# Counting a graph's edges in 25 spans of 50 destinations, straight into the attention's layout, with the feature rounds behind them

**Profiler page.** One profiled execution on the slowest core, in us unless ns is written; L12 is line 12 of the kernel. 1 busy time (PEld: TensorE's weight loads), 2 busy tenths in 40 slices (PEclk: granted clock), 3 DMA queues, 4 the chain that ended last, 5 costly groups with the idle time before them and its releaser, 6 DMA issues.

```text
span 1980.7 us, 24631 instructions
## 1 busy us (share of the span) xinstructions
PE 1841.1 (93%) x8438; PEld 1157.9 (58%) x8439; DVE 746.3 (38%) x1757; ACT 403.9 (20%) x1065; POOL 131.6 (7%) x170
## 2 busy tenths in 40 slices
PE   7999999999899999599997999999999999699895
PEld 4555566567533334366666965555579579455563
DVE  3212222497788989511114401151111124522121
ACT  2341210024312222111002422000221211212121
POOL 0000000000000000111114100000000000022221
PEclk9999999999999999699998999999999999799898
DMA  6003100000000101545555211010010013546575
GB/s 186 0 1 133 38 0 1 21 0 1 21 31 31 49 25 42 199 144 189 185 189 159 77 48 47 2 48 0 1 48 1 0 63 94 206 106 155 160 183 133
DMA packets 53756, 149.59 MB, mean 76 GB/s; under 512 B 9394, under 2 KB 20038, under 8 KB 53157
## 3 DMA queue, kind: packets, MB, share of 16 engines
q1 hardware_dynamic: 34101, 88.97, 13.0%
q0 software_dynamic: 12032, 37.59, 7.8%
q10 hardware_dynamic: 7536, 21.85, 3.1%
HBM read 117.92 MB, written 37.83 MB: 79 GB/s over the span
## 4 chain that ended last, share of the span: by engine, by line
PE 82%; DVE 8%; DMA 4%; issue 2%; DVEq 2%; ACT 1%; POOL 0%; ACTq 0%; SPq 0%; POOLq 0%
PE PS L691 24%; PE PS L1020 10%; PE PS L701 8%; PE PS L840 5%; PE PS L1130 5%; PE PS L1150 4%; PE PS L762 4%; PE PS L1102 4%; DVE WRA L1779 3%; PE PS L1088 3%; PE PS L1061 3%; PE PS L929 2%; DMA WS<-in_fW 2%; PE PS L938 2%; DVE WRB L1779 2%
## 5 line engine op out<-in xcount | busy, mean ns | idle before, releaser
L691 PE MATMUL PS<-WS,XT 128*125 128x384 f32 x960 | 313.8, 489 | 1.4 <-issue 1.4
L691 PEld LDWEIGHTS PS<-WS,XT 128*125 128x125 f32 x960 | 180.6, 189 | 129.7 <-issue 3.9
L1020 PE MATMUL PS<-WS,XGT 128*128 x600 | 199.5, 490 | 0.0
L1020 PEld LDWEIGHTS PS<-WS,XGT 128*128 128x128 f32 x600 | 113.1, 192 | 74.5 <-issue 2.2
L701 PE MATMUL PS<-XT,WS 128*128 128x416 f32 (+1 forms) x432 | 151.2, 512 | 0.0
L1779 DVE SCALAR_TENSOR_TENSOR WRA<-RB,U,AT 125x500 f32<-125x500 f32 (+1 forms) x240 | 140.0, 647 | 8.5 <-ACT AT L1255 6.6
L1913 DVE TENSOR_TENSOR YS<-PS,EBB 128x768 f32<-128x768 f32 x48 | 46.0, 958 | 245.6 <-PE PS L1020 191.2
L701 PEld LDWEIGHTS PS<-XT,WS 128*128 128x128 f32 x432 | 81.6, 189 | 69.2 <-issue 69.2
L1130 PE MATMUL PS<-WS,XGT 128*128 x288 | 105.0, 518 | 11.6 <-DMA WS<-in_fW 10.5
L929 PE MATMUL PS<-WRA,F 125*64 125x500 f32 (+1 forms) x480 | 100.0, 535 | 10.0 <-DVE WRA L1779 9.5
L584 POOL DMA_INDIRECT XG<-xn_rows,IDX x53 | 52.1, 982 | 761.7 <-DVEq L1874 642.1
(11 more groups left out here) (313 smaller groups left out, 2234.8 us busy)
## 6 DMA issues: line engine op xcount, KB each, us to landing
WS<-in_ewT SPq DMA_DIRECT2D x8, 2304.0 KB, 10.4
WS<-in_fW SPq DMA_DIRECT2D x16, 1152.0 KB, 8.3
WS<-in_w SPq DMA_DIRECT2D x5, 2304.0 KB, 9.5
expert_rows<-YS ACTq DMA_DIRECT2D x25, 384.0 KB
xn_rows<-XN ACTq DMA_DIRECT2D x20, 336.0 KB
RB<-expert_rows SPq DMA_DIRECT2D x12, 488.3 KB
WS<-in_wp SPq DMA_DIRECT2D x2, 2304.0 KB
WS<-in_W SPq DMA_DIRECT2D x2, 2304.0 KB, 8.2
```

The costliest lines, as they stand in the source:

```text
L691: last = nc.tensor.matmul(ps[0:T, 0:HC], lhsT[:, k, t * T:(t + 1) * T], w[:, k, b * HC:(b + 1) * HC], start=(k == 0), stop=(k == KC - 1))
L1020: last = nc.tensor.matmul(PS[:, 4 + 2 * a + b, 0:HC], XGT[:, a, k, :], WS[:, bass.ds(slot, 1), k * C + b * HC:k * C + (b + 1) * HC].rearra ...
```

**Starting point.**

| | before |
|---|---|
| median of 3 runs | 1987.79 us (1981.37 to 1990.49) |
| span of the profiled execution | 1980.7 us |
| PE busy | 1841.1 us (93%) |
| DVE busy | 746.3 us (38%) |
| ACT busy | 403.9 us (20%) |
| counting stage in the trace, first feature round to first weighted matmul | 375.0 to 525.6 us |
| tiles counted (pairs of one-hots) | 192 |
| PE, mean of one counting matmul, 416 columns | 340 ns |

**Computes.**

```python
ft = einsum('nhd,od->nho', hv, W)                 # 12 heads of 64
e = leaky_relu(a1[src] + a2[dst], 0.2)
w = exp(e - segment_max(e, dst)[dst])
alpha = w / max(segment_sum(w, dst)[dst], 1e-16)
agg = segment_sum(alpha[:, :, None] * ft[src], dst)
out = relu((agg + res).reshape(n, 768))
...
# the inputs:
src = randint(20000, 0, 1250)
dst = sort(minimum((1250 * uniform(20000) ** 2.0).astype(int32), 9999))
```

**Patch.** The destinations are counted in 25 windows of 50. The one-hot of the source becomes 128 wide, over the source's place in its block of 125; the other becomes 500 wide, over 50 destinations times 10 blocks of sources. One matmul of 500 columns a tile gives, with sources on the partitions, what AT holds, and ScalarE writes it to AT with its axes exchanged. There are no AROW and no transposes. A turn is three tiles, with three slots, at least two turns a window; four PSUM banks take the windows in rotation. All 20 feature rounds stand behind the last window. VectorE waits for the last window alone, not for the feature rounds, before it makes weighted matrices, and the loads of RB wait for neither.

```diff
-SLOTS = 6
+MAGIC = float(3 << 22)
+WD = 50
+NW = N // WD
+KW = WD * NT
+WB = 4
+SLOTS = 3
...
-            if u == 2:
-                sp.wait_ge(tr_emptied, len(TRR))
...
-        pool.wait_ge(pe_filled, J.filled(J.at[f"proj0_{NT - 1}"] + 1))
-        nc.gpsimd.iota(iota_i, pattern=[[1, N]], base=0, channel_multiplier=0).then_inc(consts, 1)
+        nc.gpsimd.iota(iok_i, pattern=[[1, KW]], base=0, channel_multiplier=0).then_inc(consts, 1)
...
-        for g in range(NT):
-            n = nc.tensor.value_load(table[0:1, 1, g:g + 1], min_val=2, max_val=TURNS)
-            done_before = nc.tensor.value_load(table[0:1, 2, g:g + 1], min_val=0, max_val=TURNS * NT)
+        for w in range(NW):
+            n = nc.tensor.value_load(table[0:1, 1, w:w + 1], min_val=2, max_val=TURNS)
+            done_before = nc.tensor.value_load(table[0:1, 2, w:w + 1], min_val=0, max_val=TURNS * NW)
+            ps = PS[:, w % WB, 0:KW]
 
             def counted(u, first):
                 for k in range(SLOTS):
                     pe.wait_ge(oh_ready, u * (2 * SLOTS) + 2 * k + 2)
-                    for c, (o, w) in enumerate(CH):
-                        last = nc.tensor.matmul(PS[0:T, 3 * (g % 2) + c, 0:w], OHD[:, k, :], OHS[k][:, o:o + w],
-                                                start=(first and k == 0), stop=True, skip_group_check=True)
-                    last.then_inc(oh_free, 1)
-
-            for q in range(2):
-                turn_round(round_of["ft", g, q])
-            if g >= 2:
-                pe.wait_ge(arow_ready, 3 * (g - 1))
+                    nc.tensor.matmul(ps, OHS[:, k, :], OHK[:, k, :], start=(first and k == 0), stop=True,
+                                     skip_group_check=True).then_inc(oh_free, 1)
+
+            if w >= WB:
+                pe.wait_ge(at_ready, w - WB + 1)
             counted(done_before, True)
             with nc.tensor.Fori(1, n) as j:
                 counted(done_before + j, False)
...
-            if g >= 1:
-                for q in range(3):
-                    turn_round(round_of["at", g - 1, q])
-        for q in range(3):
-            turn_round(round_of["at", NT - 1, q])
+        for r in range(len(TRR)):
+            turn_round(r)
...
+        for w in range(NW):
+            act.wait_ge(acc_done, w + 1)
+            nc.scalar.activation(AT[:, :, w * WD:(w + 1) * WD], PS[0:T, w % WB, 0:KW].rearrange("p (d s) -> p s d", s=NT),
+                                 ACT.Copy).then_inc(at_ready, 1)
+        for r in range(len(TRR)):
+            empty_round(r)
...
-                    V.tensor_scalar(OHD[:, k, :], iota[0:T, g * T:(g + 1) * T], ES[:, 1, bass.ds(tile + k, 1)],
-                                    None, ALU.is_equal).then_inc(oh_ready, 1)
-                    V.tensor_scalar(OHS[k], iota[0:T, :], ES[:, 0, bass.ds(tile + k, 1)],
-                                    None, ALU.is_equal).then_inc(oh_ready, 1)
-
-
-        dve.wait_ge(tr_emptied, len(TRR))
+                    V.tensor_scalar(OHS[:, k, :], io128, ES[:, 0, bass.ds(tile + k, 1)], None,
+                                    ALU.is_equal).then_inc(oh_ready, 1)
+                    V.tensor_scalar(OHK[:, k, :], iok, ES[:, 1, bass.ds(tile + k, 1)], -float(KW * w), ALU.subtract,
+                                    ALU.is_equal).then_inc(oh_ready, 1)
+
+
+        dve.wait_ge(at_ready, NW)
```

More of the change, by code:

```diff
@@ L203, in graph_transformer @@
     io128_i = sb("io128_i", [T, P], I32)
+    iok_i = sb("iok_i", [T, KW], I32)
     cursor[0] = top - XNB * C * 4 - 8192
@@ L207, in graph_transformer @@
     ES = sb("ES", [T, 2, ETP])
+    SBL = sb("SBL", [T, ETP])
     wide = sb("wide", [D, P])
-    attn_sb = sb("attn_sb", [D, 2 * H])
-    vv = sb("vv", [P, 2 * H])
     vz = sb("vz", [P, KC, AR])
@@ L238, in graph_transformer @@
     cursor[0] = base
[L239 to L242, removed]
+    cursor[0] = base + 5024
+    OHK = sb("OHK", [T, SLOTS, KW], BF16)
+    OHS = sb("OHS", [T, SLOTS, P], BF16)
     zeros = sb("zeros", [T, P], BF16)
-    AROW = sb("AROW", [T, 2, N])
+    assert cursor[0] <= base + 5024 + 4 * 2 * DMAX * 4
     cursor[0] = rb_base = base + 5024 + 4 * 2 * DMAX * 4 + 2 * DMAX * 4 + 4 * P * 4 + 64
@@ L250, in graph_transformer @@
     LR = {1: sb("LR1", [P, 2, T])}
[L251 to L256, removed]
-    WBD = sb("WBD", [P, 2 * P])
-    gidx = sb("gidx", [80, 2, NT])
-    gidx_i = sb("gidx_i", [80, 2, NT], I32)
+    assert cursor[0] <= top - XNB * C * 4 - 8192 - 4512, cursor[0]
+    cursor[0] = top - XNB * C * 4 - 8192 - 4512
+    WBD = sb("WBD", [P, 2 * P])
+    attn_sb = sb("attn_sb", [D, 2 * H])
+    vv = sb("vv", [P, 2 * H])
+    iok = sb("iok", [T, KW], F16)
+    gidx = sb("gidx", [80, 2, NW])
+    gidx_i = sb("gidx_i", [80, 2, NW], I32)
     tidx = sb("tidx", [80, 2])
@@ L262, in graph_transformer @@
     mnx = sb("mnx", [80, 2, 2])
[L263 to L267, removed]
+    hit = sb("hit", [80, 2, 2, NW])
+    rng = sb("rng", [2 * NW, 1])
+    span = sb("span", [1, 8, NW])
+    table = sb("table", [1, 3, NW], I32)
     assert cursor[0] <= top - XNB * C * 4 - 8192
@@ L371, in graph_transformer @@
     wide_ready, edge_f, ranged, table_ready = sem("wide_ready"), sem("edge_f"), sem("ranged"), sem("table_ready")
-    oh_ready, oh_free, acc_done, arow_ready, tr_filled, tr_emptied = (sem(s) for s in (
-        "oh_ready", "oh_free", "acc_done", "arow_ready", "tr_filled", "tr_emptied"))
+    oh_ready, oh_free, acc_done, at_ready, tr_filled, tr_emptied = (sem(s) for s in (
+        "oh_ready", "oh_free", "acc_done", "at_ready", "tr_filled", "tr_emptied"))
     vz_ready, gmax_ready, arw_ready, r_exp, r_out, f_ready = (sem(s) for s in (
@@ L422, in graph_transformer @@
     R_ROWS = -(-H * N // C)
[L423 to L428, removed]
+    TRR = [(t, q) for t in range(NT) for q in range(2)]
     assert R_ROWS * C <= 2 * N // P * P * C
@@ L563, in _ @@
         nc.gpsimd.iota(io128_i, pattern=[[1, P]], base=0, channel_multiplier=0).then_inc(consts, 1)
-        nc.gpsimd.iota(gidx_i, pattern=[[T, 2], [T, NT]], base=0, channel_multiplier=0).then_inc(consts, 1)
+        nc.gpsimd.iota(gidx_i, pattern=[[WD, 2], [WD, NW]], base=0, channel_multiplier=0).then_inc(consts, 1)
         nc.gpsimd.iota(tidx_i, pattern=[[80, 2]], base=0, channel_multiplier=1).then_inc(consts, 1)
-        pool.wait_ge(pe_filled, J.filled(J.at[f"proj0_{NT - 1}"] + 1))
-        nc.gpsimd.iota(iota_i, pattern=[[1, N]], base=0, channel_multiplier=0).then_inc(consts, 1)
+        nc.gpsimd.iota(iok_i, pattern=[[1, KW]], base=0, channel_multiplier=0).then_inc(consts, 1)
         pool.wait_ge(w_ready, 2 * NT * len(UNITS))
@@ L724, in _ @@
                 for k in range(2):
-                    last = nc.tensor.transpose(ps[0:2 * NT, k * 80:(k + 1) * 80],
+                    last = nc.tensor.transpose(ps[0:2 * NW, k * 80:(k + 1) * 80],
                                                hit[:, k, :, :].rearrange("p a b -> p (a b)"), ident[0:80, 0:80])
@@ L730, in _ @@
                 ps = begin(J.at["rng"])
-                nc.tensor.transpose(ps[0:1, 0:2 * NT], rng, ident[0:2 * NT, 0:2 * NT]).then_inc(pe_filled, 1)
+                nc.tensor.transpose(ps[0:1, 0:2 * NW], rng, ident[0:2 * NW, 0:2 * NW]).then_inc(pe_filled, 1)
                 pe.wait_ge(gw_in, 48)
@@ L812, in turn_round @@
         def turn_round(r):
-            kind, g, q = TRR[r]
+            t, q = TRR[r]
             if r >= 2:
@@ L817, in turn_round @@
             ps = PS[0:T, 6 + r % 2, :]
[L818 to L827, removed]
+            for k in range(3):
+                last = nc.tensor.matmul(ps[:, k * P:(k + 1) * P], XT[:, 3 * q + k, t * T:(t + 1) * T], WBD[:, 0:P],
+                                        start=True, stop=True)
             last.then_inc(tr_filled, 1)
-        round_of = {key: r for r, key in enumerate(TRR)}
-        for g in range(NT):
-            n = nc.tensor.value_load(table[0:1, 1, g:g + 1], min_val=2, max_val=TURNS)
-            done_before = nc.tensor.value_load(table[0:1, 2, g:g + 1], min_val=0, max_val=TURNS * NT)
+        for w in range(NW):
+            n = nc.tensor.value_load(table[0:1, 1, w:w + 1], min_val=2, max_val=TURNS)
+            done_before = nc.tensor.value_load(table[0:1, 2, w:w + 1], min_val=0, max_val=TURNS * NW)
+            ps = PS[:, w % WB, 0:KW]
             def counted(u, first):
@@ L850, in _ @@
                 counted(done_before + j, False)
-            nc.tensor.matmul(PS[0:T, 3 * (g % 2) + 2, 0:16], zeros[:, 0:T], zeros[:, 0:16], start=False, stop=True,
+            nc.tensor.matmul(ps[:, 0:16], zeros, zeros[:, 0:16], start=False, stop=True,
                              skip_group_check=True).then_inc(acc_done, 1)
-            if g >= 1:
-                for q in range(3):
-                    turn_round(round_of["at", g - 1, q])
-        for q in range(3):
-            turn_round(round_of["at", NT - 1, q])
+        for r in range(len(TRR)):
+            turn_round(r)
         pe.wait_ge(tr_emptied, len(TRR))
```

(49 more changed lines are left out.)

**Estimate beforehand.** VectorE paces counting, TensorE the weighted sums; from about 375 us, 92 + 18 + 28 + 2 = 140 puts the first weighted matmul at 515, 10.6 us earlier (12 with lead, about 2 lost to clock): 1978 us, between 1958 and 2003.

**Outcome.** Change in run time: +1.5%.

The changed kernel took 2016.62 us (median of 4 runs, 2014.35 to 2018.52), the kernel before 1985.67 us beside it: a ratio of 1.0148, 95% interval 1.0114 to 1.0183. It is slower by 31 us; 1978 us were forecast.

The account below looks back on a forecast made before the run.

Parts of the forecast that it names:

- What bounds the stage: From first projection to first weighted matmul: VectorE paces counting; TensorE binds the weighted sums behind, so delay is paid in full.
- The tile: VectorE's counting: a narrow one-hot pair starts every 0.42 us, against 0.62; 210 tiles at 0.44 us make 92 us.
- waits for a slot: VectorE's counting: a little ring stall, taking the tile from 0.42 to 0.44 us.
- The window change: Between counting windows: 25 changes instead of 10, at 0.7 us each from TensorE's 0.79 us of issue, cost 18 us.
- the sum: From about 375 us to the first weighted matmul: 92 + 18 + 28 + 2 = 140 us, so it comes at 515.
- The feature rounds: Behind the last window: all rounds exposed, paced by ScalarE at 2.78 us a pair, 28 us plus 2 for last eviction.
- The matrices that VectorE builds meanwhile: During the last feature rounds: VectorE's six weighted slots, built meanwhile, give back about 2 us.
- The strongest way to the other side: Counting: TensorE's clock falls, 500 columns take twice as long, ring closes in 0.55 us a tile; about 2000 us; slower 0.26.
- The ring of three slots: Counting: little stall within 0.44 us a tile; at TensorE's lower clock it closes in about 0.55 us a tile.

**Why the prediction was wrong.**

The main cause of the 31 us is VectorE's idle time at the window changes. At each of 25 windows its sequencer (the part that fetches and issues the engine's instructions) reads three values from a table in SBUF, 0.62 to 0.65 us each from start to start, and starts a loop. In the trace of the changed kernel that is 48.5 us of idle time with no engine awaited; with the values taken from constants of the program, on VectorE and on TensorE, it was 1.3 us, and the kernel took 1953.16 us in place of 2016.62. The second part is the feature rounds, 30 us in the open behind the last window: with them put back between the windows alone, the kernel took 1990.0 us, within 0.4% of the kernel before. Together the two cost more than the 31 us; the rest of the change wins part of it back.

Point by point:

- **What bounds the stage: right.** The prediction had VectorE pace the counting, and TensorE bind the stage of weighted sums behind it, so that a later first weighted matmul is paid in full. It came 28.2 us later, and the span grew by 31.8.
- **The tile: right in size, a little short in sum.** A narrow pair of one-hots starts every 0.42 us, as worked out from the wide ones, and 207 tiles were counted for 210 forecast. 0.14 to 0.2 us more were lost between turns of the loop, where the prediction had added 0.02 us a tile for waits for a slot. With constants and the same three slots it was 0.06 to 0.10 us between most turns, so the part that went is the sequencer's work and not the ring. So counting without the changes took about 100 us (374.6 to 523.5 less 48.5), for 92 forecast.
- **The window change: the step that failed.** 0.7 us a change was taken from 0.79 us that TensorE idles at one group change of the kernel before, 18 us in all. But VectorE paces the stage, and it reads three values where TensorE reads two: 48.5 / 25 = 1.94 us a change. The term is 30 us too small, and about four fifths of the miss in the sum (179 us from first tile to first weighted matmul, for 140); most of the rest are the 8 us of counting. VectorE's timeline before shows no such gap. There the sequencer was 1.9 us ahead of a VectorE that needed 0.62 us a tile, and began to read the table while seven one-hots had not yet started. With a tile of 0.42 us it has no lead: its first read starts 0.04 us after the last one-hot ends. So the change brought out a cost that had been there, besides making it more frequent. That it is the narrower tile which takes the lead away is read from the traces: with turns of six tiles and six slots, as in the kernel before, the lead was 0.25 us.
- **The feature rounds: right.** 28 us for the rounds plus 2 for the last eviction were forecast; from the last counting matmul to the first weighted one 30 us were measured. The matrices that VectorE builds meanwhile were to give back 2 us; the sums from the first weighted matmul to TensorE's next kind of work took 18.8 us, for 20.3 before.
- **The strongest way to the other side: the clock did it, the price did not follow.** The prediction's other side was a TensorE at its lower clock that makes VectorE wait for slots. TensorE did fall to 1.2 GHz (granted 0.50): it was busy 15.7 of 25 us in the stretch before the fall to 0.57, and 14.5 of 25 at 0.50, and a counting matmul of 500 columns went from 385 to 599 ns, 1.6 times and not twice. But a turn of three took 1.46 us there, or 0.49 us a tile, for 0.55 on the other side. With matmuls added whose result nobody reads, which held the clock at 1.00, the same turn took 1.46 us too, and the last counting matmul started at 523.7 us for 523.0, so the low clock was no cause of the later first weighted matmul. That kernel took 2011.33 us, 1.0105 of the kernel before (1.0067 to 1.0144), an interval that overlaps with that of the changed kernel (1.0114 to 1.0183). A slower result was given 0.26, and for the wrong reason.
- **The ring of three slots (the one-hots that VectorE may be ahead of TensorE): no cause.** In the changed kernel VectorE's waits for a slot were 1.6 us in the whole stage. With six slots it still idled 1.7 us at each change.

What is left of the change, once its two costs are taken away, is a gain: with constants and with the rounds between the windows it took 1933.92 us, 0.9725 of the kernel before (0.9675 to 0.9774). Constants alone gave the kernel before only 0.9961, most of it on TensorE, since there VectorE read its table while it had one-hots queued. Why the sequencer can't get ahead of a 0.42 us tile was not measured by itself. In the trace its register operations often end 0.02 to 0.06 us before the instruction that they serve, which fits a sequencer about as slow as the engine it feeds. With constants the medians show 8 us of gain beyond the 55.7 us of the stage; the two profiled executions, the slowest of one kernel and the fastest of the other, do not show them.

The Trainium skill, page "DMA: Bandwidth & Descriptors", section "Latency and other measured facts", puts the floor of a `tensor_load` at about 600 ns. The reads here agree with it from start to start (0.62 us), of which the load's own record is 0.30 us and the register operations behind it 0.18 to 0.21. By that figure 25 x 3 reads would be 45 us, an estimate, beside the 48.5 us of idle time measured, in which the loop's start is contained.

**What to carry to other kernels.**

Here the values that a sequencer read from memory cost nothing while its engine had instructions queued, and 1.94 us each time when it had none. Before instructions are made narrower or loops more numerous, look at when the reads start, not only at gaps between instructions: a lead of 1.9 us that shrank to nothing turned every loop change into idle time. And work that fills an engine's idle time is nearly free where it stands: the rounds between the windows let the first weighted matmul start 24.9 us earlier than the same rounds put last, which stood 30 us in the open.

**What the hardware showed unexpectedly.**

- Half the TensorE clock cost nothing where VectorE paces: 214 ns more for a matmul, and a turn of three took 1.46 us at a granted 0.50 and at 1.00.
- A wait is booked to the semaphore that came last, and the sequencer's own reads can hide in it: 6.6 us "for ScalarE" were gone when TensorE read no table.
- Doubling the slots left 1.7 of the 1.94 us of idle time at a change; slots bound how far an engine may run ahead, and here they were not what set it.
